# Second attention: mask added by VectorE, alternate turned blocks copied by ScalarE, weight loads moved by two tiles

## The edit

Three things change. (1) The mask of the second attention is added to the scores in PSUM by VectorE, in fp32; before, TensorE accumulated it by a bfloat16 product with the identity, and TensorE's work began with a wait for the bfloat16 band (`band_ready`). (2) The turned blocks of every second unit are copied out of PSUM by ScalarE, ahead of the exponentials of the next units; before, VectorE copied them after both maxima. (3) The loads of the second attention's weights in the expert stage are issued 4 tiles ahead of their split in place of 6.

```diff
@@ -978,7 +978,7 @@
         xs_in, y_out = [sem(f"e_xs_in{n}") for n in range(2)], [sem(f"e_y_out{n}") for n in range(2)]
         raw = sb("qkv_raw", [P, KC, E1])
         qkv_in, hi_ready, lo_ready = sem("e_qkv_in"), sem("e_qkv_hi"), sem("e_qkv_lo")
-        SPLIT_AT, AHEAD = (10, 18, 26), 6
+        SPLIT_AT, AHEAD = (10, 18, 26), 4
         block = ctx.enter_context(nc.Block())
 
         def expert_of(engine, j):
@@ -1170,17 +1170,17 @@
         vv = sb("v1", [P, TPB, E1])
         attnT = sb("attnT1", [P, NOUT, S])
         qT, kT = sb("qT1", [P, 2, S]), sb("kT1", [P, 2, S])
-        band_f, band, ident_b = sb("band_f", [P, 2, P]), sb("band", [P, 2, P], BF16), sb("ident_b", [P, P], BF16)
+        band = sb("band", [P, 2, P])
         pr, prT = sb("pr", [P, NPR, 2, W3]), sb("prT", [P, 2, 2, W3])
         nmax, sums, inv = (sb(n, [P, NPR, 2]) for n in ("nmax1", "sums1", "inv1"))
         GOT = 2 * TPB
         got = sb("got", [P, GOT, TOP, D])
         got_in, first_added, added, ctx_in = [sem(f"l1_got{b}") for b in range(B)], sem("l1_first_added"), sem("l1_added"), sem("l1_ctx_in")
         st = layernorm_buffers(sb, "ln2")
-        (band_fill, band_ready, link, ctx_hi, ctx_ready, hn_ready, item_psum, item_kept, item_split, s_psum, max_ready, exp_ready, inv_ready, p_ready,
-         t_psum, t_read, pv_done, o_read) = (sem(f"l1_{n}") for n in (
-             "band_fill", "band_ready", "link", "ctx_hi", "ctx_ready", "hn_ready", "item_psum", "item_kept", "item_split", "s_psum", "max_ready", "exp_ready",
-             "inv_ready", "p_ready", "t_psum", "t_read", "pv_done", "o_read"))
+        (band_fill, masked, link, ctx_hi, ctx_ready, hn_ready, item_psum, item_kept, item_split, s_psum, max_ready, exp_ready, inv_ready, p_ready,
+         t_psum, t_read, t_read_too, pv_done, o_read) = (sem(f"l1_{n}") for n in (
+             "band_fill", "masked", "link", "ctx_hi", "ctx_ready", "hn_ready", "item_psum", "item_kept", "item_split", "s_psum", "max_ready", "exp_ready",
+             "inv_ready", "p_ready", "t_psum", "t_read", "t_read_too", "pv_done", "o_read"))
         block = scope.enter_context(nc.Block())
 
         def item_bank(item):
@@ -1193,13 +1193,21 @@
             k0, k1 = max(0, qt - 1), min(TPB - 1, qt + 1)
             return g, qt, k0, (k1 - k0 + 1) * P
 
-        def edges(qt, tile):
-
+        def edges(u):
+
+            qt, both = u % TPB, psum[:, 2 * (u % 2):2 * (u % 2) + 2]
             if qt == 0:
-                return tile[:, P:2 * P], band[:, 1]
+                return both[:, :, P:2 * P], band[:, 1:2].to_broadcast([P, 2, P])
             if qt == TPB - 1:
-                return tile[:, 0:P], band[:, 0]
-            return tile[:, 0:W3].rearrange("p (c n) -> p c n", n=P)[:, 0:3:2, :], band[:]
+                return both[:, :, 0:P], band[:, 0:1].to_broadcast([P, 2, P])
+            return both[:, :, 0:W3].rearrange("p a (c n) -> p a c n", n=P)[:, :, 0:3:2, :], band[:].unsqueeze(1).to_broadcast([P, 2, 2, P])
+
+        def wait_turned(engine, u):
+
+            if u % 2:
+                engine.wait_ge(t_read_too, u // 2 + 1)
+            else:
+                engine.wait_ge(t_read, u // 2 + 1)
 
         @block.sync
         def _(sp):
@@ -1210,10 +1218,10 @@
 
         @block.gpsimd
         def _(pool):
-            pool.memset(band_f[:], 0.0).then_inc(band_fill, 1)
+            pool.memset(band[:], 0.0).then_inc(band_fill, 1)
             pool.wait_ge(band_fill, 1)
-            pool.affine_select(out=band_f[:, 0], in_=band_f[:, 0], compare_op=ALU.is_ge, fill=MASKED, base=0, pattern=[[1, P]], channel_multiplier=-1).then_inc(band_fill, 1)
-            pool.affine_select(out=band_f[:, 1], in_=band_f[:, 1], compare_op=ALU.is_ge, fill=MASKED, base=0, pattern=[[-1, P]], channel_multiplier=1).then_inc(band_fill, 1)
+            pool.affine_select(out=band[:, 0], in_=band[:, 0], compare_op=ALU.is_ge, fill=MASKED, base=0, pattern=[[1, P]], channel_multiplier=-1).then_inc(band_fill, 1)
+            pool.affine_select(out=band[:, 1], in_=band[:, 1], compare_op=ALU.is_ge, fill=MASKED, base=0, pattern=[[-1, P]], channel_multiplier=1).then_inc(band_fill, 1)
             for t in range(NT):
                 if t >= GOT:
                     pool.wait_ge(added, t - GOT + 1)
@@ -1285,19 +1293,14 @@
                     pe.wait_ge(exp_ready, u - 1)
                 for a in range(2):
                     half = slice(a * DH1, (a + 1) * DH1)
-                    mm(psum[:, 2 * (u % 2) + a, 0:w], qT[half, g % 2, qt * P:(qt + 1) * P], kT[half, g % 2, k0 * P:k0 * P + w], start=True, stop=False)
-
-            def mask(u):
-                for a in range(2):
-                    out, fill = edges(u % TPB, psum[:, 2 * (u % 2) + a])
-                    last = mm(out, ident_b[:], fill, start=False, stop=True)
+                    last = mm(psum[:, 2 * (u % 2) + a, 0:w], qT[half, g % 2, qt * P:(qt + 1) * P], kT[half, g % 2, k0 * P:k0 * P + w], start=True, stop=True)
                 last.then_inc(s_psum, 1)
 
             def turn_probs(u):
                 w = place(u)[3]
                 pe.wait_ge(p_ready, u + 1)
                 if u:
-                    pe.wait_ge(t_read, u)
+                    wait_turned(pe, u - 1)
                 else:
                     ramp_read()
                 for a in range(2):
@@ -1308,7 +1311,7 @@
             def product(u):
                 g, qt, k0, w = place(u)
                 b, p = divmod(g, NP1)
-                pe.wait_ge(t_read, u + 1)
+                wait_turned(pe, u)
                 if qt == 0:
                     if g:
                         pe.wait_ge(o_read, g)
@@ -1324,10 +1327,7 @@
                 if u < N_UNITS:
                     scores(u)
                     scores(u + 1)
-                    mask(u)
-                    mask(u + 1)
-
-            pe.wait_ge(band_ready, 1)
+
             for what in RAMP:
                 item(what)
             two_scores(0)
@@ -1380,6 +1380,11 @@
                                                 accum_out=sums[:, u % NPR, a:a + 1])
                 last.then_inc(exp_ready, 1)
 
+            def keep_turned(u):
+                w = place(u)[3]
+                act.wait_ge(t_psum, u + 1)
+                nc.scalar.activation(prT[:, u % 2, :, 0:w], psum[:, T_BANK:T_BANK + 2, 0:w], ACT.Copy).then_inc(t_read_too, 1)
+
             def keep_out(g):
                 act.wait_ge(pv_done, (g + 1) * TPB)
                 nc.scalar.activation(attnT[:, g % NOUT], psum[:, OUT_BANK], ACT.Copy).then_inc(o_read, 1)
@@ -1396,6 +1401,7 @@
                 b, d = divmod(n, STEPS)
                 if d == 2 and b + 1 < B:
                     high_ctx(b + 1)
+                keep_turned(2 * n + 1)
                 exps(2 * n + 2)
                 keep_item(item_at(n, True))
                 exps(2 * n + 3)
@@ -1449,11 +1455,18 @@
                     for i in range(TPB):
                         normalise(b, i)
 
+            def mask(u):
+                if u >= N_UNITS:
+                    return
+                out, fill = edges(u)
+                dve.wait_ge(s_psum, u + 1)
+                v.tensor_tensor(out, out, fill, ALU.add).then_inc(masked, 1)
+
             def maxima(u):
                 if u >= N_UNITS:
                     return
                 w = place(u)[3]
-                dve.wait_ge(s_psum, u + 1)
+                dve.wait_ge(masked, u + 1)
                 v.tensor_reduce(nmax[:, u % NPR], psum[:, 2 * (u % 2):2 * (u % 2) + 2, 0:w], AX.X, ALU.max, negate=True).then_inc(max_ready, 1)
 
             def invert(u):
@@ -1496,6 +1509,7 @@
                     dve.wait_ge(item_psum, number["k", b - 2, NP1 - 1] + 1)
                 v.tensor_tensor(ctx[b % 2][1][:], ctx_raw[:], ctx[b % 2][0][:].bitcast(F32), ALU.subtract).then_inc(ctx_ready, 1)
 
+            dve.wait_ge(band_fill, 3)
             low_ctx(0)
             for n in range(TOP):
                 for t in range(TPB):
@@ -1503,15 +1517,14 @@
             dve.wait_ge(added, TPB)
             for i in range(TPB):
                 statistics(0, i)
-            dve.wait_ge(band_fill, 3)
-            chain.add(v.tensor_copy(ident_b[:], ident[:]))
-            v.tensor_copy(band[:], band_f[:]).then_inc(band_ready, 1)
             chain.wait()
             layernorm_scales(nc, chain, st, x_tok, 0)
             for i in range(TPB):
                 normalise(0, i)
             for what in RAMP:
                 finish_item(what)
+            mask(0)
+            mask(1)
             maxima(0)
             maxima(1)
             for u in range(2):
@@ -1520,9 +1533,10 @@
             for n in range(N_STEPS):
                 finish_item(item_at(n, False))
                 keep_turned(2 * n)
+                mask(2 * n + 2)
+                mask(2 * n + 3)
                 maxima(2 * n + 2)
                 maxima(2 * n + 3)
-                keep_turned(2 * n + 1)
                 invert(2 * n + 2)
                 divide(2 * n + 2)
```

## The program it belongs to

```python
# layer 1, attention: 16 heads of 64, window 128
q = (query @ Wq).reshape(Bq, Sq, NUM_HEADS, HEAD_DIM).transpose(0, 2, 1, 3)
k = (key @ Wk).reshape(Bq, Sq, NUM_HEADS, HEAD_DIM).transpose(0, 2, 1, 3)
v = (value @ Wv).reshape(Bq, Sq, NUM_HEADS, HEAD_DIM).transpose(0, 2, 1, 3)
idx = jnp.arange(Sq)
local_mask = jnp.abs(idx[:, None] - idx[None, :]) > WINDOW
scores = jnp.einsum('bhqd,bhkd->bhqk', q, k) / jnp.sqrt(jnp.float32(HEAD_DIM))
scores = jnp.where(local_mask, -jnp.inf, scores)
attn = jax.nn.softmax(scores, axis=-1)
out = jnp.einsum('bhqk,bhkd->bhqd', attn, v)
out = out.transpose(0, 2, 1, 3).reshape(Bq, Sq, EMBED)
return out @ Wo

# the program
x = x + _L0_xattn_ref(_layernorm(x, axis=-1), mask_BxS_ik0, ctx_1024, mask_BxS2_ik1, ...)
x = x + _L0_ffn_ref(_layernorm(x, axis=-1), ...)
x = x + _L1_xattn_ref(_layernorm(x, axis=-1), ctx_1024, ctx_1024, ...)
x = x + _L1_ffn_ref(_layernorm(x, axis=-1), ...)
```

## Baseline

| | |
|---|---|
| time, median of 3 runs | 1503.04 us (1501.07 to 1509.41) |
| the profiled execution: its time, its span | 1505.69 us, 1504.0 us |
| TensorE (PE) busy | 1198.5 us, 80% of the span |
| VectorE (DVE) busy | 812.1 us, 54% |
| ScalarE (ACT) busy | 547.4 us, 36% |
| expert stage, about | 470 to 771 us of the span |
| second attention, about | 777 to 1285 us of the span |

### Profiler output for the unedited kernel

The page is one execution under the profiler, slowest core; times in us unless marked ns, Lnnn a source line. Parts: engine busy times, 40 slices in busy tenths (PEclk is TensorE's granted clock), DMA queues, the critical chain, the costliest instruction groups (busy, mean ns, idle before and its releaser), DMA issues. The chain is left out here.

```text
span 1504.0 us, 20563 instructions
## 1 busy us (share of the span) xinstructions
PE 1198.5 (80%) x7490; PEld 879.2 (58%) x7490; DVE 812.1 (54%) x1700; ACT 547.4 (36%) x1206; POOL 152.2 (10%) x210
## 2 busy tenths in 40 slices
PE   3398889888515998999946899999999998399047
PEld 2143333334515998889945677776776776377036
DVE  6568786673562111101104876777677567547961
ACT  1034443453102332323313444444344344058540
POOL 4030201000072000000034200000000000000000
PEclk9589997799556999999978999999999999799569
DMA  5432313211874555555512100000000000200001
GB/s 171 149 93 78 104 53 105 82 60 35 267 258 168 204 175 185 172 202 206 175 53 60 43 2 1 15 1 2 1 1 1 1 1 1 105 1 0 0 1 56
DMA packets 60930, 123.69 MB, mean 82 GB/s; under 512 B 10176, under 2 KB 30784, under 8 KB 60704
## 3 DMA queue, kind: packets, MB, share of 16 engines
q1 hardware_dynamic: 49776, 94.83, 19.0%
q0 software_dynamic: 9136, 23.61, 5.1%
q10 hardware_dynamic: 1920, 3.93, 0.8%
HBM read 92.46 MB, written 29.88 MB: 81 GB/s over the span
## 5 line engine op out<-in xcount | busy, mean ns | idle before, releaser
L1379 ACT ACTIVATE pr<-psum,nmax 128x256 f32<-128x256 f32 (+1 forms) x256 | 132.1, 525 | 184.7 <-DVE nmax L1457 184.7
L638 DVE TENSOR_REDUCE nmax<-psum 128x1 f32<-128x512 f32 x256 | 160.0, 678 | 46.5 <-PE psum L474 46.4
L575 ACT ACTIVATE probs<-psum 128x1024 f32<-128x1024 f32 x128 | 124.5, 1022 | 151.3 <-PE psum L485 151.3
L1073 ACT ACTIVATE hidT<-psum,b1T 128x128 f32<-128x128 f32 x312 | 88.9, 368 | 193.8 <-PE psum L1037 193.7
L1037 PE MATMUL psum<-xT,w 128*128 128x128 f32 x1248 | 152.8, 283 | 0.0
L1094 DVE TENSOR_TENSOR y<-psum,b 128x256 f32<-128x256 f32 x39 | 16.5, 424 | 248.5 <-PE psum L1048 248.5
L1037 PEld LDWEIGHTS psum<-xT,w 128*128 128x128 f32 x1248 | 149.7, 200 | 0.5 <-DVE xT L1087 0.4
L1048 PE MATMUL psum<-w_all,hidT 128*128 x624 | 141.0, 379 | 0.0
L474 PE MATMUL psum<-ks,qs 50*128 50x512 f32 x256 | 108.2, 556 | 38.7 <-DMA ks<-k_scr 29.0
L1048 PEld LDWEIGHTS psum<-w_all,hidT 128*128 128x128 f32 x624 | 115.7, 190 | 14.1
L1457 DVE TENSOR_REDUCE nmax<-psum 128x2 f32<-128x512 f32 (+1 forms) x128 | 99.5, 818 | 45.1 <-PE psum L1293 45.0
(11 more groups left out here) (270 smaller groups left out, 1833.1 us busy)
## 6 DMA issues: line engine op xcount, KB each, us to landing
w<-in_w SPq DMA_DIRECT2D x39, 1024.0 KB, 5.1
w_all<-in_w SPq DMA_DIRECT2D x8, 1024.0 KB, 12.0
xs_scr<-zeros POOLq DMA_DIRECT2D x8, 624.0 KB, 6.9
xs<-xs_scr SPq DMA_DIRECT2D x39, 128.0 KB, 5.0
ys_scr<-y POOLq DMA_DIRECT2D x39, 128.0 KB, 2.0
ks<-k_scr SPq DMA_DIRECT2D x32, 144.0 KB
qs<-q_scr SPq DMA_DIRECT2D x32, 136.0 KB
x_tok<-in_x SPq DMA_DIRECT2D x4, 512.0 KB, 8.9
```

Source lines behind the costliest of these rows:

```text
L575: nc.scalar.activation(probs[:, c % 2, 2 * p:2 * p + 2], psum[:, S2_FIRST + 2 * p:S2_FIRST + 2 * p + 2], ACT.Exp).then_inc(probs_ready, 1)
L638: v.tensor_reduce(nmax[:, i % NBUF, at:at + 1], got("max", i, s), AX.X, ALU.max, negate=True).then_inc(item_read, 1)
L1073: nc.scalar.activation(hidT[:, j % 2, m], ps_h[j % 2][:, m], ACT.Gelu_apprx_tanh, bias=bias).then_inc(T_ready, 1)
L1379: last = nc.scalar.activation(pr[:, u % NPR, a, 0:w], psum[:, 2 * (u % 2) + a, 0:w], ACT.Exp, bias=nmax[:, u % NPR, a:a + 1], accum_out=su ...
```

## Measured

New time over old: 0.9847, so faster.

The changed kernel takes 1482.49 us (median of 4 runs, 1475.94 to 1484.62) against 1503.44 us; the ratio is 0.9847 with a 95% interval of 0.9805 to 0.989. It is faster by 21 us, less than half of the 44 us that were forecast. The profiled execution has a span of 1480.2 us.

What follows compares the result with a forecast made beforehand. The prediction took TensorE to bound the second attention, busy for 399 of 415 us. Its terms, loads -14, start -10 and steps -20 us, summed to 1503 - 44 = 1459 us, range 1445 to 1477.

Steps and rivals of the forecast that it cites:

- Loads: Expert stage: weight loads issued two tiles later find the buffer free, ending TensorE's tile waits and lowered clock; -14 us.
- Start: Attention's start: without the wait for the bfloat16 band, k and v items run ahead and h starts earlier; -10 us.
- Steps: Attention's 64 steps: masks no longer hold TensorE about 0.3 us between scores and turned blocks; -20 us.
- The price of the copy: Attention steps: VectorE gives up one copy of 0.82 us against two added masks of 1.1 us a step.
- ScalarE's earlier copy ends waits before the value product: Attention steps: offsets the gain lost in about twelve steps without a second item; no separate size given.
- The rival that was named: Attention steps: mask and ScalarE's copy delay probabilities about 1.1 us in every step, +70 against -44, 1529 us; chance slower 0.02.

## Afterwards

### Why the prediction was right in direction and wrong in size

The main cause of the 21 us: the weight loads issued two tiles later, which end two gaps of the expert stage, and TensorE's first products of the attention, which no longer wait for the bfloat16 band. With these two parts alone the kernel took 1483.5 us, ratio 0.9849, and the whole change has 0.9847. Masks and copies, which the forecast priced at another 20 us, added nothing that the times show; a few us either way would be lost in their spread (the intervals of both ratios reach about 6 us to each side).

The spans of the two profiled executions differ by 23.8 us, 20.2 less than the 44 us of the forecast. Of these 20.2 us, 13.0 are missing in the steps of the attention, 1.7 at its start and 2.7 at its end. The stretches ahead of the experts and behind the attention, which the change does not touch, were 2.6 and 0.2 us longer.

**Loads: right.** The forecast was -14 us, from 8.6 us of waits plus the clock lost after them. The expert stage went from 307.7 to 293.7 us, and with the loads alone the kernel went from 1506.3 to 1491.1 us. The load of the second and third matrix had each stood in the DMA queue 12.4 us for VectorE, with the next tokens behind it.

**Start: right, a little less.** Forecast -10 us; the stretch from the context to the first turned block went from 43.1 to 34.8 us, -8.3. The k and v products now run under the additions and the layer norm, as forecast, and TensorE then idles 4.65 us for the normalised tokens. The granted clock was 0.56 in the 10 us that hold the gap and 0.51 in the next 5 us, and eight score products took 2.50 in place of 1.35 us.

**Steps: wrong; this step failed.** The forecast took the 0.3 us that the masks held TensorE in each of 64 steps, -20 us. It let the longer way from scores to probabilities in about twelve steps cancel against waits that ScalarE's earlier copy would end, and put VectorE's added work off the path in most steps. Measured between turned blocks, the steps gave -7.0 us. The 0.3 us was right where TensorE has other work: 40 steps lost 0.29 us each, -11.5. Twelve steps wait for probabilities, as forecast, but there nothing cancelled: they grew by 1.7 us together. Eleven more gained nothing either, and grew by 2.8 us together: in most of them TensorE waits for VectorE, for its copy of the step's first block or for the low part of h. About 1.0 of the 2.8 us fell in one step that ran at a lowered clock behind such a wait (8.21 in place of 7.22 us). That step took 8.2 us in both other runs with masks on VectorE too, and 7.2 us in those with masks on TensorE.

What sets the loop in the twelve steps is when the exponentials can start. Nine of them took 5.57 us before: 2.15 from the first turned block to the second, 3.42 from there to the next step. They take 5.69 after: 1.81 and 3.88. The masks' 0.34 us came off the first part, and the second grew by 0.46, since the exponentials started 1.62 in place of 1.08 us after the second turned block. In the changed kernel two things hold them, and each of the two alone holds them equally long:

- The copy on ScalarE. It waits for the turned block, and in ScalarE's program the exponentials stand behind it. With the first maximum brought forward past the second mask, the maximum was ready at 1204.18 us and the exponentials began at 1204.41, when the copy let them, 1.61 us after the turned block; these steps stayed at 5.69 us.
- The two masks on VectorE ahead of the first maximum. With masks on VectorE and every copy back on VectorE, nothing stood ahead of the exponentials on ScalarE; the first maximum released them, again 1.61 us after the turned block, and most of these steps took 5.76 us.

With the copy on ScalarE and the masks still on TensorE, these steps took 5.99 us (2.15 and 3.84) and the kernel 1491.7 us, 8 us slower than with the later loads and the earlier start alone. That ScalarE keeps its order shows in that run too: a first maximum was there at about 858.1 us, ScalarE stood idle until 858.32 us, then made the copy, and took the exponential at 858.81 us. The Trainium skill, page "PSUM — Partial Sum Buffer", section "Engine vs sequencer instructions", says that ScalarE's and VectorE's queues are strictly first in, first out; this trace agrees.

What made the other eleven grow is not separated: in the steps after a layer norm, 7.7 us before, either part alone took about 8.1 us (8.04 with the masks moved, 8.12 with the copies moved), and both together 8.09.

**The price of the copy was not the error.** The copy of 768 columns took 0.81 us on ScalarE and 0.96 us on VectorE. The Trainium skill, page "VectorE: DVE Perf Modes", section "The TRN2 errata — SBUF-src ops pay a fixed extra latency per instruction", gives ScalarE, from PSUM, 172 cycles plus the number of columns over a mode factor, at 1.2 GHz. With a factor of 1 that is an estimate of 0.78 us; the trace agrees within 4%. The forecast had masks of 0.42 and 0.7 us and the trace shows 0.42 and 0.70. What it missed was what stands ahead of the exponentials, on ScalarE and on VectorE.

**"ScalarE's earlier copy ends waits before the value product": true, and worth nothing there.** Those waits fell from 15.6 to 3.4 us, and TensorE then waited 16.1 us for probabilities, where it had waited 1.1 us. The wait moved by one place in the loop.

**Each half alone is worse.** With masks and copies both on VectorE the steps took 465.4 us, 10.1 more than before, since the copy stood behind two masks and two maxima (26.1 us of waits at the value product). With only the copies moved they took 462.9. Together they took 448.2: the value product no longer waits for a copy behind the masks, and with the masks off TensorE the block is turned 0.34 us earlier, so the copy ends earlier. The forecast priced the masks and counted the copy only as relief.

**The end of the attention: not in the forecast.** It took 20.6 in place of 18.0 us in the profiled execution, at a lowered clock; the last section shows the rows. The rival that was named, 1.1 us of delay in every step and 1529 us, did not come about: 40 steps got shorter.

### What to carry to other kernels

Before a saving on the busiest engine is multiplied by the number of steps, sort the steps: in those that end in a wait, the loop of dependences sets the time, and only work on that loop counts (here 40 steps gained 11.5 us and 23 lost 4.5 us). When work moves to an engine with idle time, look at what stands behind it in that engine's order; here the copy held the exponentials, and so did the masks, so that taking away either hold alone gained nothing. A load that waited 12.4 us for a semaphore held up the token loads behind it in its queue; issue such a load when its buffer is already free.

### What the runs showed of the hardware

The lowered clock came also without one long gap, and not in each execution. At the attention's end TensorE had been busy for less than half of 5 us, in short pieces; then, in the changed kernel, the clock fell (columns: the stretch, its length, busy time and count of PE, PEld, DVE, ACT and POOL, the granted clock, DMA share and GB/s):

```profile
1245.00:1250.00 5.00, 2.21 (x27) 1.52 (x24) 3.81 (x9) 2.78 (x9) 0.00 (x0) 1.00 0.00 0
1250.00:1255.00 5.00, 4.21 (x27) 3.48 (x28) 0.00 (x0) 1.19 (x2) 0.00 (x0) 0.55 0.02 3
1255.00:1260.00 5.00, 5.00 (x19) 4.16 (x18) 0.42 (x1) 0.00 (x0) 0.00 (x0) 0.77 0.00 0
```

In the run with the first maximum ahead of the second mask the same place, as thinly filled, kept the full clock:

```profile
1242.00:1247.00 5.00, 2.31 (x27) 1.62 (x24) 3.95 (x10) 2.58 (x9) 0.00 (x0) 1.00 0.00 0
1247.00:1252.00 5.00, 4.21 (x36) 3.43 (x35) 0.00 (x0) 1.19 (x2) 0.00 (x0) 1.00 0.02 3
```

The fall cost the changed kernel's profiled execution about 2.7 us (20.6 against 17.9 us from the last turned block to the next stage). The run with only the copies moved lost clock there as well (0.66 in the 5 us from 1256 us on, 19.2 us for the end), and the other runs did not. Why it fell in these two executions stays open, and no trace shows how often it does.
